# In the last turn of a half: four selections ahead of the message, the attribute remainder behind the last selection (VectorE, edge-conditioned graph layer)

**Profiler page.** How to read it: one execution, slowest core, us unless ns; L and a number is a source line. 1 busy time by engine, 2 the same in 40 slices (tenths; PEclk the granted TensorE clock), 3 DMA queues, 4 the chain that set the end, 5 groups by cost and what they waited for, 6 DMA issues and landing times.

```text
span 865.6 us, 23247 instructions
## 1 busy us (share of the span) xinstructions
PE 786.8 (91%) x7240; PEld 713.2 (82%) x7240; DVE 568.9 (66%) x2283; ACT 228.8 (26%) x355; POOL 643.8 (74%) x675
## 2 busy tenths in 40 slices
PE   0679999999999999999999999999999999999997
PEld 0568888888888888888888888888888888888886
DVE  7566666666666666666666666666666666666664
ACT  3622222222222222222222222222222222222221
POOL 4777777777777777777777777777777777777774
PEclk9999999999999999999999999999999999999998
DMA  7633543533443544443443453453353353354351
GB/s 200 116 77 79 110 91 81 114 86 81 103 97 81 103 97 83 96 103 81 95 107 81 89 110 81 84 116 81 81 118 83 81 113 85 81 112 89 81 109 31
DMA packets 156666, 81.96 MB, mean 95 GB/s; under 512 B 132326, under 2 KB 145232, under 8 KB 156654
## 3 DMA queue, kind: packets, MB, share of 16 engines
q1 hardware_dynamic: 132446, 48.24, 25.3%
q0 software_dynamic: 21088, 32.43, 18.8%
q10 hardware_dynamic: 3120, 1.15, 0.5%
HBM read 52.63 MB, written 2.40 MB: 64 GB/s over the span
## 4 chain that ended last, share of the span: by engine, by line
PE 64%; DVE 11%; POOL 10%; issue 10%; DVEq 3%; DMA 2%; ACT 1%; POOLq 0%; SPq 0%
PE ps_g L567 37%; PE ps_l L540 15%; POOL gathered L349 10%; PE ps_ag L552 7%; DVE pick L747 6%; PE ps_l L529 3%; DVEq L781 2%; DVE gathered L768 1%; DVE nat_r L720 1%; DMA stackT<-stack 1%; PE ps_l L521 1%; DMA x_sb<-x_in 0%; DVE msg L760 0%; DMA gathered<-h_rows,idx 0%; PE ps_l L519 0%
## 5 line engine op out<-in xcount | busy, mean ns | idle before, releaser
L349 POOL DMA_INDIRECT gathered<-h_rows,idx x659 | 635.0, 964 | 205.9 <-issue 200.2
L567 PE MATMUL ps_g<-h_part,pick 125*128 125x288 bf16 x3675 | 674.1, 286 | 39.3 <-DVE pick L747 39.3
L567 PEld LDWEIGHTS ps_g<-h_part,pick 125*128 125x128 bf16 x3675 | 354.6, 115 | 61.5 <-issue 46.9
L540 PE MATMUL ps_l<-w_sb,relu 97*128 97x96 f32 x1616 | 291.3, 264 | 0.0
L540 PEld LDWEIGHTS ps_l<-w_sb,relu 97*128 97x128 f32 x1616 | 267.1, 193 | 20.9
L747 DVE TENSOR_SCALAR pick<-srcx 125x384 bf16<-125x384 f16 x1250 | 264.6, 276 | 11.0 <-issue 10.4
L760 DVE TENSOR_TENSOR msg<-ps_l,gathered 128x384 f32<-128x384 f32 x202 | 112.3, 556 | 213.1 <-PE ps_l L540 206.5
L552 PEld LDWEIGHTS ps_ag<-hot,msg 128*96 128x96 f32 x1616 | 230.5, 165 | 25.2 <-DVE msg L760 2.8
L424 ACT ACTIVATE relu<-ps_l 96x512 f32<-96x512 f32 x202 | 119.7, 593 | 412.0 <-PE ps_l L529 410.7
L552 PE MATMUL ps_ag<-hot,msg 128*96 128x32 f32 x1616 | 225.2, 222 | 3.1 <-DVE aggT L788 2.9
L529 PE MATMUL ps_l<-stackT,w_s 122*96 122x512 bf16 x202 | 78.3, 388 | 5.9 <-DMA stackT<-stack 5.3
(11 more groups left out here) (71 smaller groups left out, 115.4 us busy)
## 6 DMA issues: line engine op xcount, KB each, us to landing
gathered<-h_rows,idx POOLq DMA_INDIRECT x659, 2.5
srcb<-src_rows SPq DMA_DIRECT2D x50, 187.5 KB
nat<-attr_half SPq DMA_DIRECT2D x52, 136.0 KB
out_rows<-fin_sb ACTq DMA_DIRECT2D x24, 46.9 KB
x_sb<-x_in SPq DMA_DIRECT2D x1, 1050.0 KB
idx<-src_half SPq DMA_DIRECT2D x51, 8.0 KB, 1.7
stackT<-stack SPq DMA_TRANSPOSE x51
x_sb<-x_in SPq DMA_DIRECT2D x2, 336.0 KB
```

Source lines behind the costliest of these rows:

```text
L349: pool.indirect_dma_start(g_sb[k][:, j, :], None, h_dram[:, :], bass.IndirectOffsetOnAxis(ap=idx_sb[k][:, j:j + 1], axis=0)).then_inc(gath ...
L540: last = mm(ps_l2[s % 2][:, j * D:(j + 1) * D], r_sb[s % 2][:, j * TILE:(j + 1) * TILE], w2_sb[:, :], start=True, stop=True)
L567: last = mm(ps[:, 0:NPARTS * D], pick[k][:, c, at * TILE:(at + 1) * TILE], h_part[:, c].rearrange("p n f -> p (n f)"), start=(c == 0), sto ...
```

**Old kernel.**

- median of 3 executions: 867.66 us (867.23 to 867.81)
- the profiled execution's own time: 867.51 us
- its span in the profile: 865.6 us
- TensorE matmul busy: 786.8 us, 91%
- GpSimd busy: 643.8 us, 74%
- VectorE busy: 568.9 us, 66%
- ScalarE busy: 228.8 us, 26%
- granted TensorE clock, mean: 0.996 of full speed

**Computes.**

```python
h   = relu(layernorm(x))                       # 3125 x 96
w   = relu(edge_attr @ W1.T + b1) @ W2.T + b2  # 103125 x 96, per edge
msg = w * h[src]                               # gather of source rows
agg = segment_sum(msg, dst)                    # 3125 x 96
out = x + relu(h @ Ws.T + bs + agg @ Wn.T + bn)
```

**Patch.** With `q` the turn within a half (0 to 3), HALF = 4. In turn 3 the first part of the selections (four of them, chunks 18 to 21) is built before `message` and not after `one_hot`; the attribute remainder, before ahead of `one_hot`, is formed behind the second part of the selections (chunks 22 to 24). Turns 0 to 2 are as they were, and no operation is added or left out.

```diff
                 if q == 0:
                     for j in peg_ends(ek, eq) if not known(eu) or 0 < 2 * eu + ek else []:
                         evacuate(eu, ek, j)
+                if q == HALF - 1 and more:
+                    picks(nu, nk, q, 0)
                 if before:
                     message(pu, ps)
                 if q:
@@
                 if q == 0 and more:
                     attr_lo(nu, nk)
-                if q == 3 and more:
-                    attr_r(u + 1, k)
                 if before:
                     one_hot(pu, ps)
-                if more:
+                if q < HALF - 1 and more:
                     picks(nu, nk, q, 0)
                 if adds:
                     at = window(qu, qs)
                 if more:
                     picks(nu, nk, q, 1)
+                if q == HALF - 1 and more:
+                    attr_r(u + 1, k)
                 if s == CHUNK_S + 1 and not (known(u) and u == 0):
                     dve.wait_ge(chunk_done, u)
```

**Outcome.** Run time went up by 1.4%.

The changed kernel takes 879.41 us (878.19 to 881.2), the one before in the same comparison 867.73 us (867.23 to 868.41): ratio 1.0136, 95% interval 1.0117 to 1.0155. It is slower by 1.4%.

A forecast was written before the change was run, and what follows sets the result against it. GpSimd's string of 659 gathers (834.6 us) was taken to bound the kernel, with 20.7 us before it and 10.3 us behind its last start untouched. The change summed to 0 us: 867.5 us, range 865.0 to 870.0.

The forecast's parts named there:

- TensorE's wait of 39.3 us for the last selection would nearly vanish: TensorE, start of a half: 48 waits, 0.82 us each; the last selection would come up to 1.18 us earlier.
- It would not leave the span: Whole kernel: TensorE's 39.3 us would turn up as more of VectorE's wait for gathered rows, 19.9 us before.
- The sum is 0 us: Whole span: net effect 0 us, within what the gathers' own durations may move; same was given 0.70.
- the gathers' own durations: GpSimd's gathers: 1.04 us beside selections, 0.94 us elsewhere; another placing could shift the string a microsecond or two either way.
- this risk: Early selections meet one gather more in some 50 halves, 0.10 us each: 5 us, 872.5 us; slower overall 0.16.
- The gathers' string would take 834.6 us however fast TensorE is: GpSimd's 659 gathers, from 20.70 to 855.27 us: 658 steps of 1.27 us, gaps of 0.30 us being issue.

**Why the prediction was wrong.**

The main cause: GpSimd's string of 659 gathers sets the time of this kernel, and VectorE's new order makes the gathers longer. Their busy time went from 635.0 to 648.4 us, 13.4 of the 13.8 us by which the span grew; in eleven profiles of nine kernels the span is the gathers' busy time plus 230.4 to 231.1 us, and no gather behind the first waits more than 0.32 us. Of the 13.4 us, 7.1 lie beside the four selections that were put ahead of the message: the gathers there take 12.8 us more than the 0.942 us each of an undisturbed one (they are 12.8 us over), against 5.7 us at the old place. 2.9 us lie in the rest of the last turn and 3.4 us in the other turns.

- *TensorE's wait of 39.3 us for the last selection would nearly vanish.* Half right: 15.3 us were left, in 28 halves and not 48. In a kernel with VectorE's old order and a finer semaphore (TensorE starts on the first 18 selections and waits for the last seven a turn later) it vanished altogether.
- *It would not leave the span, since the gathers run from start to end without waiting for another engine.* Right, and this is the firmest part: VectorE's wait for gathered rows rose from 19.9 to 89.3 us, and TensorE's for VectorE's aggregate from 2.9 to 31.6 us. With the finer semaphore and no selection moved, the kernel took 873.2 us against 875.2 us, a ratio of 0.9964 (0.9940 to 0.9989): a wait of some 40 us taken from TensorE bought 0.4%.
- *The sum is 0 us but for a microsecond or two either way, from the gathers' own durations.* This is the step that failed. The term was named, and as a risk even its direction: the early selections might meet one gather more in each of 50 halves, 0.10 us each, 5 us at the worst. The 0.10 us came from one gather of 1.04 us against 0.94, and it was a fair one for the old place, where 51 gathers beside the four were 0.11 us over on average. The new place, directly behind the row of the turn before and in what had been 1.38 us of VectorE's idle time, had another price: 60 gathers, 0.21 us over on average, single ones 0.59 us. So it was nine gathers more, not 50, but each dearer, and the turns around them lost 6.3 us that the sum did not have. That the loss comes near the 5 us of this risk where both kernels were timed again on another chip, chip 3 (879.95 against 874.12 us), is luck.
- *The gathers' string would take 834.6 us however fast TensorE is.* It became 848.0 us (from 21.05 to 869.05 us). It did not follow TensorE's pace, but I treated it as fixed also against VectorE, which it is not: in the profiles the same 659 gathers were busy from 635.0 to 658.4 us.

The trace of the kernel before had a warning, a gather that began beside the remainder, ahead of one-hot matrix and seven selections (start, duration, operation, idle time before):

```profile
65.60 0.42 DVE L720 TENSOR_TENSOR nat_r<-nat,stack 128x272 f32<-128x272 f32 x1
...
65.70 2.52 POOL L349 DMA_INDIRECT gathered<-h_rows,idx  x1 [0.30 <-issue]
...
65.95 0.28 DVE L775 TENSOR_TENSOR hot<-local,iota_f 128x128 f32<-128x128 f32 x1
66.15 1.25 DVE L747 TENSOR_SCALAR pick<-srcx 125x384 bf16<-125x384 f16 x7
```

It ended 0.82 us behind the last selection (68.22 against 67.40), 1.58 us over. The gather of 1.04 us, beside the same kind of row, ended before the selections did. So at the old place already a meeting could cost up to 1.58 us.

What shows that VectorE's order is the cause, beside the sums: with the four selections moved alone the kernel took 879.8 us, ratio 1.0076 (1.0050 to 1.0102); with the remainder moved alone 1.0039 (1.0015 to 1.0063); with the whole change and TensorE delayed by about its old wait 1.0064 (1.0040 to 1.0089), no better than the whole change in the runs of the experiments, 1.0052 (1.0025 to 1.0079). So the order on VectorE costs the time, and TensorE's pace does not. That the four cost more than the remainder is likely, but their intervals overlap.

That a fast operation of VectorE holds the gather up is shown by the trace: beside the early four, the long gathers end 0.12 or 0.82 us behind the last of them, and where the four were built by the form that also sums its result, 0.54 us each, the gathers beside them were 0.5 us over in all and not 12.8. The Trainium skill, on the page "SBUF — State Buffer", section "Who interferes with whom", says that such scalar operations, if their operands allow it, can take a port which VectorE shares with GpSimd, and that the summing form does not; the numbers beside the four agree. The same page of the Trainium skill, section "A bandwidth-pool intuition that's wrong (but worth ruling out)", has GpSimd's DMA issue blocked until about 115 ns after VectorE's operation; the 0.12 us agree, the 0.82 us are not told there.

What stays open: the summing form did not save the time. With it the kernel took 885.5 us, and with the remainder back in its old place 891.1 us, since the gathers now met the next row of the last turn (29.2 and 27.3 us over there). What decides whether a gather slips in, is held until 0.12 us or until 0.82 us behind a row is not shown, and no run here separates the placing of a row from its length; a register read meant to break the row left no gap. Open too is why the kernel before has shorter gathers in its first timing (635.0 us) than on chip 3 (640.9 us), which makes the change cost 1.4% in the one and 0.5% in the other, while the changed kernel takes 879.4 and 880.0 us. More than half of the 11.7 us that were first measured is thus this difference in the kernel before.

**What to carry to other kernels.**

Where GpSimd issues the gathers back to back and its string sets the time, VectorE's idle time beside it is not free: price a move on VectorE by what it does to the gathers' durations. The usual price at the old place (0.11 us here) need not hold at the new one; the longest gathers of the trace, and the operation behind which they end, tell what a meeting can cost. To take a wait from another engine, try first to make the wait finer (a semaphore for the part that is needed) before moving work; here that took the whole wait away without lengthening the kernel, though it gained only 0.4%. A quick way to the cause: take the gathers' busy time from the span, and see whether the rest is the same in every kernel.

**What the runs showed of the hardware.**

Most gathers took 0.94 us. Beside the four early selections, in the first profile of the changed kernel, 40 gathers were 0.05 to 0.59 us over and ended behind the last of the four: 29 of them 0.12 us behind it, 11 about 0.82 us. In the worst cases seen outside the start of the kernel a longer row cost more: 0.59 us beside the four selections (0.75 us), 1.02 us beside remainder, one-hot matrix and three selections (1.13 us, from 417.62 to 418.75, where a gather took 1.96 us), and 1.58 us beside one-hot matrix, seven selections and remainder (1.80 us, with the remainder moved alone, where the gather at 195.95 us took 2.52 us). The cost depends on how the row meets the gather: in the kernel before, beside remainder, one-hot matrix and seven selections, one gather took 1.04 us and another 2.52 us. Four selections in the form that also sums its result, 0.54 us each where the four fast ones took 0.75 us together, cost the 118 gathers beside them 0.5 us in all.
